# A four-layer attention and feed-forward kernel: first feed-forward and third attention rebuilt, semaphores cleared inside the stage that follows

## The chip, the cores and the metric

The kernel runs on one core of one Trainium2 chip. The metric is device time in microseconds (us) of one execution. The core has five engines with queues of their own: TensorE (PE in the profile; PEld is its weight load), VectorE (DVE), ScalarE (ACT), GpSimd (POOL) and SyncE (SP), which here only issues transfers and clears semaphores.

## The reference

`x` is 16 sequences of 128 tokens with 256 features, and a context of 16 x 128 x 64. Four layers follow each other, each a layer norm, a cross attention, an addition to `x`, then a layer norm, a feed-forward, an addition. The change concerns two of the eight stages.

```python
# layer 0 feed-forward: routes every output feature of a token to 2 of 8 experts
logits = (h @ router_w.T + router_b).reshape(T, O, E)          # O = 256, E = 8
w, sel = top_k(softmax(logits), 2); w = w / sum(w)
...                                                              # c: weights summed over O, per token and expert
expert_out = einsum('th,eoh->teo', h, expert_w) + expert_b
final = einsum('te,teo->to', c, expert_out)

# layer 2 attention: 16 heads, queries of 192 dims turned by position
q_big = einsum('bshk,hkq->bshq', hidden_q @ Wq.T, w_kc_q)        # 192 per head
q_big = apply_rope(q_big); kv_r = apply_rope(kv_c)
scores = einsum('bshq,hqr->bhsr', q_big, W_qr) . einsum('bld,hdr->bhlr', kv_r, W_kr)
out = softmax(scores) @ kv_r, then w_kc_kv and Wo
```

## The kernel before

The eight stages are the entries of `phases`, run in order: `layer0_attn`, `layer0_ffn`, `latent_attn(1)`, `layer1_ffn`, `latent_attn(2)`, `layer2_ffn`, `layer3_attn`, `layer3_ffn`. Every stage is one or two blocks (`nc.Block()`). A block holds one program for each engine, written out in the order in which it runs; engines meet only through semaphores (`wait_ge`, `then_inc`), and at the end of a block all engines wait for each other. `X` stays in on-chip memory all the time, as 16 tiles of 128 tokens x 256 features. After every stage stands one more block in which SP clears that stage's semaphores (`sp.sem_clear`, L2645), 21 to 45 of them.

**layer0_ffn** (called f0 below) goes tile by tile. PE makes 2048 router logits (`logits`, four banks q) and 2048 expert outputs (`outputs`, four banks q), each bank two f32 matmuls of 512 columns (L846) and a bf16 one that adds a bias (L848). ACT copies the logits (`keep`). DVE finds the largest and second largest of eight experts by a net of maxima and minima (`two_largest`, L932 to L953) and keeps their mean in `half`. POOL subtracts `half` (L817), ACT applies a sigmoid (L895), DVE compares the logits with the second largest (L974), POOL multiplies the two (L821), DVE sums over the features (L958) and adds the eight experts one after another to `X` (L964). Buffers are in pairs, most of the tiles run in a loop (`Fori`), and PE works one tile ahead of DVE.

**latent_attn(2)** (a2 below) has two blocks. In the first, the fold, PE multiplies weights with weights: `dm` from W_qr and W_kr (L1121: 32 matmuls), `bf` from w_kc_kv and Wo (L1127), `af` from Wq and w_kc_q (L1149). The second block, `rotary_tiles`, goes over 16 tiles. A head's 192 query dims are two halves (f) of HQ = 96. For each of G8 = 8 groups of two heads, `queries` makes 2 x 2 x 96 rows (L1452), DVE multiplies them with a cosine and a sine table (L1369, L1370), POOL adds (L1346), and `rotated` multiplies with `dm` (L1462), 96 rows in, 64 out, the two heads of a group on different halves of the output. `scores` (L1179), softmax, `turn` (L1470: a transposition), `values` (L1185) and `project` (L1190) of the tile before stand between the groups, in an order that is written by hand in the PE program.

The order of everything is fixed by the text of the kernel. SP's queue issues the weight loads at a stage's start, in the order written. f0's weights come during layer0_attn (`load_f0`); at that stage's end POOL splits the biases into three bf16 parts (`split_bias`), after which SP moves them by six small transfers (L626).

Of the kernel before, what the change touches and what calls it, by code (L numbers as in the profile page):

```python
# [13 lines left out]
P = 128  # L14
# [21 lines left out]
def const_layout():  # L36

    at, off = {}, 0
    for name, n in (("ident", P), ("ones", P), ("group", P), ("below", P), ("causal", P), ("pair", 2),
                    ("cosk", DC), ("sink", DC), ("cosq", 2 * P), ("sinq", 2 * P), ("digits", 4 * DIGITS), ("first", E2)):  # L40
        at[name] = (off, n)
        off += n
    return at, off
# [11 lines left out]
def place_values():  # L55
# [8 lines left out]
    return c  # L64

def const_values():
# [27 lines left out]
    s, k = table(2 * HQ)  # L95
    put("cosq", np.concatenate([k.T[:HQ], k.T[HQ:]], 1), HQ)

    put("sinq", np.concatenate([s.T[HQ:], -s.T[:HQ]], 1), HQ)

# [53 lines left out]
def build(nc, ins, out, xrows, yrows):  # L153
    ctx = ExitStack()
    with ctx:
# [3 lines left out]
        scope, owned = [ctx], []  # L159
# [48 lines left out]
        G = sems("g", "consts x ctx out half kv kvt kvs b w bs b3 one3 ga gb gx0 gx1 gx2 gx3 yg0 yg1 yg2 yg3")  # L208

# [402 lines left out]
        b16 = A.take(2 * N0 // P).rearrange("p (m n) -> p m n", m=2)  # L612
        parts = A.take(3 * N0 // P).bitcast(BF16).rearrange("p (k m n) -> p k m n", k=3, m=2)
        b3 = A.take(N0, 3).bitcast(BF16)
        ones3 = A.take(P // 2, 3).bitcast(BF16)
        AFTER_F0 = A.at

        def load_f0(sp):
            for m, n in enumerate(("b0r", "b0e")):
                sp.dma_start(b16[:, m, :], ins[n].rearrange("a (p n) -> (a p) n", p=P)).then_inc(G["b"], 16)  # L620
            for n, t in (("w0r", rw), ("w0e", ew)):
                sp.dma_start(t, ins[n]).then_inc(G["w"], 16)
            sp.wait_ge(G["bs"], 6)
            for k in range(3):
                for m in range(2):
                    sp.dma_start(b3[k:k + 1, m * N0:(m + 1) * N0].rearrange("a (p n) -> a p n", p=P),  # L626
                                 parts[:, k, m, :]).then_inc(G["b3"], 16)

        def split_bias(pool):
# [3 lines left out]
            pool.wait_ge(G["b"], 32)  # L633
            for k in range(3):
                st(pool.tensor_copy(parts[:, k, :, :], b16))
                st(pool.tensor_tensor(b16, b16, parts[:, k, :, :], ALU.subtract))
# [138 lines left out]
        def layer0_ffn():  # L775
            S = sems("f0", "bn seen mv var rstd xn xT xnT lg lgs net mid sub exps me mask fin ce eo xo pl")
# [5 lines left out]
            xTs = [xnT[:, :, :], A.take(KC * P).rearrange("p (c s) -> p c s", c=KC)]  # L782
            L = [b[:, :, :].rearrange("p h t -> p (h t)").rearrange("p (e o) -> p e o", e=E0) for b in (prb, prT)]
            A0 = Arena()
            EX = [A0.take(N0).rearrange("p (e o) -> p e o", e=E0) for _ in range(2)]
            MS = A0.take(N0).rearrange("p (e o) -> p e o", e=E0)
# [3 lines left out]
            hi1, mid1, lo1, low1, sm, half = (experts(1)[:, 0, :] for _ in range(6))  # L790
            ce = A.take(E0)
# [3 lines left out]

            def steps(eng, body):
                body(0, 0)
                body(1, 1)  # L800
                with eng.Fori(0, (TILES - 4) // 2) as k:
                    for u in range(2):
                        body(2 * k + (2 + u), u)
                body(TILES - 2, 0)
                body(TILES - 1, 1)

            with nc.Block() as block:
                @block.gpsimd
                def _(pool):
                    def body(i, u):  # L810
                        if not last(i, 2):
                            norm_pool(pool, S, i + 2)
                        pool.wait_ge(S["mid"], i + 1)
                        if not (type(i) is int and i < 2):
                            pool.wait_ge(S["ce"], E0 * i - E0)
                        pool.sem_inc(S["pl"], 1)
                        pool.tensor_tensor(EX[u], L[u], bc(half, E0), ALU.subtract).then_inc(S["sub"], 1)  # L817
                        pool.wait_ge(S["mask"], i + 1)
                        pool.wait_ge(S["exps"], i + 1)
                        pool.sem_inc(S["pl"], 1)  # L820
                        pool.tensor_tensor(EX[u], EX[u], MS, ALU.mult).then_inc(S["me"], 1)  # L821

                    norm_pool(pool, S, 0)
                    norm_pool(pool, S, 1)
                    steps(pool, body)

                @block.tensor
                def _(pe):
                    pe.wait_ge(G["w"], 32)
                    pe.wait_ge(G["b3"], 96)  # L830
                    pe.wait_ge(G["one3"], 1)

                    def turn(i):

                        pe.wait_ge(S["xn"], i + 1)
                        if not first(i):
                            pe.wait_ge(S["lgs"], 4 * i - 3)
                        for c in range(KC):
                            t = pe.transpose(ps[:, 0, c * P:(c + 1) * P], xn[:, c * P:(c + 1) * P], ident)
                        t.then_inc(S["xT"], 1)  # L840

                    def maps(i, u, w, m, bank, free, sig):
                        for q in range(4):
                            free(q)
                            for c in range(KC):
                                pe.matmul(ps[:, bank + q, :], xTs[u][:, c, :], w[:, (c * 4 + q) * 512:(c * 4 + q + 1) * 512],  # L846
                                          start=(c == 0), stop=False)
                            t = pe.matmul(ps[:, bank + q, :], ones3, b3[:, m * N0 + q * 512:m * N0 + (q + 1) * 512], start=False, stop=True)  # L848
                            t.then_inc(sig, 1)

                    def logits(i, u):
                        pe.wait_ge(S["xnT"], i + 1)

                        def free(q):
                            if q and not first(i):
                                pe.wait_ge(S["lgs"], 4 * i + (q - 3))
                        maps(i, u, rw, 0, 0, free, S["lg"])

                    def outputs(i, u):
                        def free(q):  # L860
                            if not first(i):
                                pe.wait_ge(S["fin"], E0 * i + (2 * q + 2 - E0))
                        maps(i, u, ew, 1, 4, free, S["eo"])

                    def body(i, u):
                        if not last(i, 1):
                            logits(i + 1, 1 - u)
                        outputs(i, u)
                        if not last(i, 2):
                            turn(i + 2)  # L870

                    turn(0)
                    logits(0, 0)
                    turn(1)
                    steps(pe, body)

                @block.scalar
                def _(act):
                    def columns(i, u):
                        act.wait_ge(S["xT"], i + 1)  # L880
# [1829 lines left out]
```

## Time and profile before

| | before |
|---|---|
| median of 3 runs | 2187.43 us (2185.8 to 2188.16) |
| the profiled execution | 2184.95 us, span 2181.5 us |
| PE busy | 1846.0 us (85%) |
| DVE busy | 1269.7 us (58%) |
| POOL busy | 866.6 us (40%) |
| ACT busy | 765.0 us (35%) |
| TensorE clock granted, mean | 0.892 |

The 3.45 us between the profiled execution's time and its span lie outside what the engines' records cover. A granted clock of 1.00 is TensorE at 2.4 GHz, 0.50 at 1.2 GHz.

### The profile page before, as it was taken

What the parts mean: (1) busy time and instruction counts of PE and PEld (TensorE: products, weight loads), DVE (VectorE), ACT (ScalarE), POOL (GpSimd) and SP (SyncE); (2) the same over time, 40 slices, a digit from 0 to 9 for tenths busy, and PEclk for the clock granted to TensorE, in tenths of its full rate; (3) what the DMA queues carried; (4) which work ended last, traced back from release to release, by engine and by line L of the source; (5) the groups of instructions that cost most, each with busy time, mean ns of one, the idle gap of its engine ahead of it and who ended that gap; (6) DMA issues with size and microseconds to landing.
All of it is one profiled execution on the core that took longest, in us unless ns stands there. A gap on an engine that the chain in (4) does not pass through costs nothing. (4 is left out here: it accounts for less than half of the span.)

```text
span 2181.5 us, 32140 instructions
## 1 busy us (share of the span) xinstructions
PE 1846.0 (85%) x11320; PEld 1243.4 (57%) x11341; DVE 1269.7 (58%) x2611; ACT 765.0 (35%) x2820; POOL 866.6 (40%) x856
## 2 busy tenths in 40 slices
PE   5998989895899995556999999997899979995695
PEld 4663323333777772225888888885555546664472
DVE  5776999995166647991545554443563235555434
ACT  4772221220256643332333333332111125661240
POOL 4663445542064434550555555553000013331345
PEclk8999999996699996556999999997799969996797
DMA  5000000003110000003000000001000000004253
GB/s 223 2 1 1 0 0 0 0 0 95 54 30 2 1 1 1 0 1 135 2 1 2 2 1 2 1 1 60 0 1 0 1 23 2 1 1 169 87 134 123
DMA packets 20743, 63.27 MB, mean 29 GB/s; under 512 B 4701, under 2 KB 13085, under 8 KB 18261
## 3 DMA queue, kind: packets, MB, share of 16 engines
q1 hardware_dynamic: 16228, 49.41, 6.3%
q0 software_dynamic: 4368, 11.93, 2.1%
q8 instruction: 89, 1.46, 0.3%
q14 instruction: 58, 0.47, 0.1%
HBM read 50.95 MB, written 10.35 MB: 28 GB/s over the span
## 5 line engine op out<-in xcount | busy, mean ns | idle before, releaser
L559 ACT ACTIVATE prb<-ps,nmx 128x128 f32<-128x128 f32 x1024 | 361.6, 376 | 97.9 <-DVE nmx L518 97.6
L553 POOL TENSOR_TENSOR prb<-prb,rden 128x512 f32<-128x512 f32 x256 | 265.9, 1039 | 318.3 <-DVE rden L523 318.2
L1346 POOL TENSOR_TENSOR arena<-arena 96x256 f32<-96x256 f32 x256 | 180.7, 725 | 211.7 <-DVE arena L1370 211.0
L559 ACT ACTIVATION_READ_ACCUMULATOR prb<-ps,nmx 128x1 f32 x1024 | 221.4, 216 | 0.0
L527 DVE COPY prT<-ps 128x512 f32<-128x512 f32 x192 | 130.4, 679 | 115.7 <-PE ps L573 114.3
L518 DVE TENSOR_REDUCE nmx<-ps 128x4 f32<-128x512 f32 x256 | 170.9, 679 | 35.3 <-PE ps L1179 34.1
L1369 DVE TENSOR_TENSOR arena<-ps,C 96x512 f32<-96x512 f32 x128 | 87.2, 682 | 162.2 <-PE ps L1452 162.2
L846 PE MATMUL ps<-arena 128*128 128x512 f32 x256 | 133.9, 647 | 27.2 <-DVE X L964 23.3
L573 PE MATMUL ps<-C,prb 128*128 128x128 f32 x768 | 124.0, 285 | 24.0 <-POOL prb L553 13.1
L846 PE MATMUL ps<-arena,xnT 128*128 128x512 f32 x256 | 130.2, 632 | 13.2 <-DVE X L964 9.4
L2068 PE MATMUL ps<-arena 128*128 128x512 f32 x256 | 121.4, 619 | 4.7 <-DVE arena L2205 4.3
L1452 PE MATMUL ps<-xnT,arena 128*96 128x128 f32 x1024 | 121.1, 274 | 0.5 <-ACT xnT L1399 0.5
L1190 PE MATMUL ps<-arena,cT 128*128 128x256 f32 x512 | 121.3, 386 | 0.0
L1452 PE MATMUL ps<-arena 128*96 128x128 f32 x1024 | 121.3, 274 | 0.0
L1452 PEld LDWEIGHTS ps<-arena 128*96 128x96 f32 x1024 | 114.3, 163 | 8.4 <-DVE arena L1370 7.3
L573 PEld LDWEIGHTS ps<-C,prb 128*128 128x128 f32 x768 | 87.2, 144 | 55.4 <-POOL prb L553 35.5
L1452 PEld LDWEIGHTS ps<-xnT,arena 128*96 128x96 f32 x1024 | 113.8, 163 | 7.9 <-DVE arena L1370 5.7
L1190 PEld LDWEIGHTS ps<-arena,cT 128*128 128x128 f32 x512 | 94.5, 192 | 16.1 <-issue 5.0
L821 POOL TENSOR_TENSOR arena<-arena 128x2048 f32<-128x2048 f32 x16 | 73.6, 4601 | 73.4 <-DVE arena L974 73.4
L530 DVE BATCH_NORM_STATS2 ST<-X 128x6 f32<-128x256 f32 x80 | 33.4, 417 | 105.1 <-PEq L1102 94.3
L548 POOL TENSOR_TENSOR RS<-VR,mhalf 128x1 f32<-128x1 f32 x80 | 44.8, 560 | 123.6 <-DVE VR L534 123.5
L2257 POOL MEMSET arena<- 128x1536 f32 x1 | 1.4, 1382 | 226.0 <-POOLq L2641 226.0
(334 smaller groups left out, 3645.9 us busy)
## 6 DMA issues: line engine op xcount, KB each, us to landing
y_rows<-prb SPq DMA_DIRECT2D x47, 128.0 KB, 1.8
arena<-in_ctx_pairs SPq DMA_DIRECT2D x4, 1024.0 KB, 7.9
arena<-in_w3gu SPq DMA_DIRECT2D x1, 4096.0 KB, 13.0
X<-in_x SPq DMA_DIRECT2D x1, 2048.0 KB, 9.3
arena<-in_w0r SPq DMA_DIRECT2D x1, 2048.0 KB, 14.4
arena<-in_w0e SPq DMA_DIRECT2D x1, 2048.0 KB, 19.0
arena<-in_w1o SPq DMA_DIRECT2D x1, 2048.0 KB, 13.0
arena<-in_w1q SPq DMA_DIRECT2D x1, 2048.0 KB, 23.5
```

The costliest lines, as they stand in the source:

```text
L518: dve.tensor_reduce(nmx[:, heads(b)], four(b), AX.X, ALU.max, negate=True).then_inc(S["mx"], 1)
L527: dve.tensor_copy(prT[:, heads(g % 4), :], four(4)).then_inc(S["prTs"], 1)
L553: pool.tensor_tensor(PR[k % 2][:, heads(b), :], PR[k % 2][:, heads(b), :], cols(rden[:, heads(b)], P), ALU.mult).then_inc(S["nrm"], 1)
L559: t = act.activation(PR[k % 2][:, h, :], ps[:, b, (h % 4) * P:(h % 4 + 1) * P], ACT.Exp, bias=nmx[:, h:h + 1], accum_out=sums[:, h:h + 1])
L573: t = pe.transpose(ps[:, 4, h * P:(h + 1) * P], PR[k % 2][:, 4 * b + h, :], ident)
L821: pool.tensor_tensor(EX[u], EX[u], MS, ALU.mult).then_inc(S["me"], 1)
L846: pe.matmul(ps[:, bank + q, :], xTs[u][:, c, :], w[:, (c * 4 + q) * 512:(c * 4 + q + 1) * 512], start=(c == 0), stop=False)
L1190: t = pe.matmul(ps[:, bank, 0:D], cT[:, c * P:(c + 1) * P], w[:, c * D:(c + 1) * D], start=(c == 0), stop=(c == 7))
L1346: pool.tensor_tensor(qr[:, u, f, :, :], qc[:, u, f, :, :], qs[:, u, 1 - f, :, :], ALU.add).then_inc(S["qs"], 1)
L1369: dve.tensor_tensor(qc[:, u, :, :, :], q, tab("cosq"), ALU.mult)
L1452: t = pe.matmul(ps[0:HQ, 4 + g % 2, (2 * f + k) * P:(2 * f + k + 1) * P], af[:, o:o + HQ], XN[p % 2][:, c, :], start=(c == 0), stop=(c == ...
L2068: t = pe.matmul(ps[:, z + j, :], wt[:, c * 1024 + f:c * 1024 + f + P], x[c], start=(c == 0), stop=(c == KC - 1))
```

## The change

There are three parts.

**Clearing.** The block for clearing is gone. `clear_stale(sp)` stands in the SP program of the next stage, after that stage's transfers, and clears the semaphores of the stage before. The semaphores of the last stage are not cleared any more.

```diff
-        for phase in phases:
-            with ExitStack() as layer:
-                owned.clear()
-                phase()
-                with nc.Block() as block:
-                    @block.sync
-                    def _(sp):
-                        for sem in owned:
-                            sp.sem_clear(sem)
+        def clear_stale(sp):
+            for sem in stale:
+                sp.sem_clear(sem)
...
+        with ExitStack() as before:
+            for phase in phases:
+                layer = ExitStack()
+                phase()
+                before.close()
+                before.push(layer)
+                stale[:] = owned
+                owned.clear()
```

On SP, between layer0_attn and the next transfers, there stood before:

```order
L651 UNCONDITIONAL_BRANCH
L2642 UNCONDITIONAL_BRANCH
L2645 ISA x25
L2641 UNCONDITIONAL_BRANCH
L2642 UNCONDITIONAL_BRANCH
L2645 ISA x21
L2641 UNCONDITIONAL_BRANCH
L1103 UNCONDITIONAL_BRANCH
```

and after the change (an ISA is one clear, a branch is a change of block):

```order
L663 UNCONDITIONAL_BRANCH
L811 UNCONDITIONAL_BRANCH
L177 ISA x25
L810 UNCONDITIONAL_BRANCH
L1123 UNCONDITIONAL_BRANCH
```

The clears have moved into f0's own block, and the second set of them stands behind the next stage's transfers.

**f0.** The loop is gone, every tile is written out. PE runs two tiles ahead: logits of tile p and outputs of tile p - 2 alternate bank by bank, the outputs over three banks. POOL subtracts and multiplies no more. DVE makes `GAP` = logit - second largest and `MID` = logit - half, and `min(1e30 * GAP, MID)`, so that the sigmoid of an expert that isn't chosen is zero. ACT takes the sigmoid expert by expert and sums it on the way (`accum_out`), and scales the expert outputs out of PSUM. POOL adds the eight scaled outputs in three steps, DVE adds the result to `X`. The experts' bias is no longer a matmul in each bank but two small ones for each tile, on the summed weights.

```diff
+                    for k in range(TILES):
+                        pool.wait_ge(S["sc"], 4 * k + 4)
+                        t = TS[k % 2]
+                        pool.tensor_tensor(t[:, 0:4, :], t[:, 0:4, :], t[:, 4:8, :], ALU.add).then_inc(S["pl"], 1)
+                        pool.tensor_tensor(t[:, 0:2, :], t[:, 0:2, :], t[:, 2:4, :], ALU.add).then_inc(S["pl"], 1)
+                        pool.tensor_tensor(t[:, 0, :], t[:, 0, :], t[:, 1, :], ALU.add).then_inc(S["sum"], 1)
...
+                    def scaled(k, q):
+                        act.wait_ge(S["eo"], n + 1)
+                        for e in (2 * q, 2 * q + 1):
+                            t = act.activation(TS[k % 2][:, e, :], ps[:, 4 + n % 3, (e % 2) * D:(e % 2 + 1) * D], ACT.Copy, scale=ce[k % 3][:, e:e + 1])
+                    def chosen(k):
+                        for e in range(E0):
+                            t = act.activation(GAP[:, e, :], GAP[:, e, :], ACT.Sigmoid, scale=2.0, accum_out=ce[k % 3][:, e:e + 1])
...
-                        dve.tensor_reduce(ce, EX[u], AX.X, ALU.add).then_inc(S["ce"], E0)
-                            fin(dve.scalar_tensor_tensor(row(X, i), ps[:, 4 + e // 2, (e % 2) * D:(e % 2) * D + D], ce[:, e:e + 1], row(X, i), ALU.mult, ALU.add))
-                        dve.tensor_tensor(MS, L[u], bc(low1, E0), ALU.is_ge).then_inc(S["mask"], 1)
+                        dve.tensor_tensor(GAP, l, bc(low1, E0), ALU.subtract).then_inc(S["gap"], 1)
+                        dve.tensor_tensor(MID, l, bc(half, E0), ALU.subtract).then_inc(S["mid"], 1)
+                        for h in range(2):
+                            r = slice(4 * h, 4 * h + 4)
+                            dve.scalar_tensor_tensor(GAP[:, r, :], GAP[:, r, :], 1.0e30, MID[:, r, :], ALU.mult, ALU.min).then_inc(S["low"], 1)
...
+                    for p in range(TILES + 2):
+                        j = p - 2
+                        for q in range(4):
+                            if p < TILES:
+                                logits(p, q)
+                            if j >= 0:
+                                outputs(j, q)
+                            if q == 0 and j >= 0:
+                                shares(j)
+                            if q == 1 and j >= 0:
+                                biases(j)
+                            if q == 3 and p + 1 < TILES:
+                                rows(p + 1)
```

On DVE, the end of a tile's work in f0 was this (the last rows of the net, then L958, L964, L974; `ps` is PSUM, all else on-chip memory):

```order
L945 TENSOR_TENSOR arena<-arena 128x256
L947 TENSOR_TENSOR arena<-arena 128x256
L949 TENSOR_TENSOR arena<-arena 128x256
L953 TENSOR_SCALAR arena<-arena 128x256
L958 TENSOR_REDUCE arena<-arena 128x8
L964 SCALAR_TENSOR_TENSOR X<-ps,arena,X 128x256 x8
L974 TENSOR_TENSOR arena<-prb,arena 128x2048
```

and is now:

```order
L970 TENSOR_TENSOR arena<-arena 128x256
L972 TENSOR_SCALAR arena<-arena 128x256
L544 BN_STATS ST<-X 128x6
L546 BN_AGGR MV<-ST 128x2
L548 TENSOR_SCALAR VR<-MV 128x1
L978 TENSOR_TENSOR arena<-prb,arena 128x2048
L980 TENSOR_TENSOR arena<-prb,arena 128x2048
L985 SCALAR_TENSOR_TENSOR arena<-arena 128x1024 x2
L554 TENSOR_SCALAR xn<-X,MV,RS 128x256
L942 TENSOR_TENSOR X<-ps,X 128x256
L947 TENSOR_TENSOR X<-arena,X 128x256
```

The eight additions to X and the sum over features have gone from DVE, two subtractions and two selections over all 2048 logits have come.

**a2** (`rotary_attn`). The 96 query dims of a half are cut into 64 and 32. Four heads make three blocks of 128 rows: two blocks hold the 64-dim parts of two heads each, the third the 32-dim parts of all four. So a tile has G6 = 6 groups of 2 x 2 x 128 rows instead of 8 groups of 2 x 2 x 96. `rotated` multiplies each head's part by itself, on a quadrant of the array (64 rows in, 64 out, L1565) or an eighth (32 in, 64 out, L1569). The fold makes the two parts by matmuls that take turns (64 and 32 columns of weights). The tables come by a transfer of their own (`turns`).

```diff
-                        for f in range(2):
-                            pe.wait_ge(S["qs"], 2 * n + f + 1)
-                            for k in range(2):
-                                t = pe.matmul(ps[DC * k:DC * k + DC, 6 + g // 4, (g % 4) * P:(g % 4 + 1) * P], dm[:, f, 2 * g + k, :],
-                                              qr[:, g % 2, f, k, :], start=(f == 0), stop=(f == 1))
+                        pe.wait_ge(S["qs"], 2 * n + 2)
+                        for k in range(2):
+                            i, b = blocks(g)[k]
+                            for f in range(2):
+                                x = qr[:, g % 2, f, k, :]
+                                if b < 2:
+                                    for v in range(2):
+                                        t = pe.matmul(ps[r:r + DC, 6 + b, s], da[DC * v:DC * v + DC, f, 2 * i + b, :], x[DC * v:DC * v + DC, :], start=(early and f == 0), stop=(not early and f == 1))
+                                else:
+                                    for v in range(4):
+                                        t = pe.matmul(ps[r:r + DC, 6 + v // 2, s], db[32 * v:32 * v + 32, f, i, :], x[32 * v:32 * v + 32, :], start=(early and f == 0), stop=(not early and f == 1))
...
+                            pe.matmul(ps[DC * v:DC * v + DC, f, m * DC:(m + 1) * DC], q[:, 0:64], kr[:, h, :], start=True, stop=True)
+                            t = pe.matmul(ps[r:r + 32, 2, (4 * f + i) * DC:(4 * f + i + 1) * DC], q[:, 64:HQ], kr[:, h, :], start=True, stop=True)
```

On PE, from one tile's scores on, the rows of a2 were (the second number of a size is the columns, the first the columns of weights; x counts matmuls):

```order
L1179 MATMUL ps<-KVT,rT 128x128 x16
L1452 MATMUL ps<-xnT,arena 96x128 x24
L1462 MATMUL ps<-arena 64x128 x4
L1470 MATMUL ps<-C,prb 128x128 x4
L1452 MATMUL ps<-xnT,arena 96x128 x8
L1462 MATMUL ps<-arena 64x128 x4
L1470 MATMUL ps<-C,prb 128x128 x4
L1452 MATMUL ps<-xnT,arena 96x128 x8
```

and are now:

```order
L1181 MATMUL ps<-KVT,rT 128x128 x16
L1548 MATMUL ps<-xnT,arena 128x128 x16
L1565 MATMUL ps<-arena 64x128 x8
L1576 MATMUL ps<-C,prb 128x128 x4
L1548 MATMUL ps<-xnT,arena 128x128 x8
L1569 MATMUL ps<-arena 64x128 x16
L1576 MATMUL ps<-C,prb 128x128 x8
L1548 MATMUL ps<-xnT,arena 128x128 x8
```

The first group's queries have moved ahead of the scores, and the rotated part has grown from 4 matmuls a group to 8 or 16.

Smaller edits: `load_f0` splits only the router's bias (three small transfers instead of six, L626), and the constants loaded at the start shrink from 1358 to 846 columns.

## Rows read from the trace of the kernel before

**Rows 1.** Stretches: start:end, length, busy us (records) of PE, PEld, DVE, ACT, POOL, clock, DMA, GB/s.
```profile
170.20:172.50 2.30, 0.00 (x0) 0.00 (x0) 0.00 (x0) 0.00 (x0) 0.00 (x0) 1.00 0.08 7
172.50:525.00 352.50, 304.76 (x672) 104.48 (x672) 321.50 (x416) 72.74 (x97) 166.79 (x48) 0.95 0.00 0
...
1028.00:1509.90 481.90, 472.46 (x4256) 396.45 (x4256) 229.42 (x464) 172.82 (x657) 251.18 (x336) 0.99 0.01 1
...
2177.50:2181.50 4.00, 0.00 (x0) 0.00 (x0) 0.00 (x0) 0.00 (x0) 0.00 (x0) 0.50 0.00 0
```

**Rows 2.** Timeline of DVE, f0's first and one later tile: start us, us, row [idle before].
```profile
187.23 1.23 DVE L932 TENSOR_TENSOR arena<-prb 128x1024 f32<-128x1024 f32 x1 [9.86 <-ACT prb L888]
...
299.09 4.30 DVE L964 SCALAR_TENSOR_TENSOR X<-ps,arena,X 128x256 f32 x8 [0.24 <-DVE arena L958]
303.42 2.29 DVE L974 TENSOR_TENSOR arena<-prT,arena 128x2048 f32<-128x2048 f32 x1
305.63 0.42 DVE L915 BATCH_NORM_STATS2 st<-X 128x6 f32 x1
...
306.53 4.96 DVE L932 TENSOR_TENSOR arena<-prb 128x1024 f32<-128x1024 f32 x1
311.42 1.21 DVE L933 TENSOR_TENSOR arena<-prb 128x1024 f32<-128x1024 f32 x1
...
317.53 2.28 DVE L958 TENSOR_REDUCE arena<-arena 128x8 f32<-128x2048 f32 x1
320.06 4.38 DVE L964 SCALAR_TENSOR_TENSOR X<-ps,arena,X 128x256 f32 x8 [0.25 <-DVE arena L958]
```

**Rows 3.** Timeline of POOL in that later tile.
```profile
305.92 4.50 POOL L821 TENSOR_TENSOR arena<-arena 128x2048 f32<-128x2048 f32 x1 [4.80 <-DVE arena L974]
```

**Rows 4.** Timeline of PE in that tile; x counts records, two for each f32 matmul.
```profile
309.07 0.44 PE L839 MATMUL ps<-C,xn 128*128 128x128 f32 x2
309.99 1.98 PE L846 MATMUL ps<-arena 128*128 128x512 f32 x4 [0.47 <-ACT arena L881]
311.90 0.38 PE L848 MATMUL ps<-arena 3*128 3x512 bf16 x1
312.22 1.99 PE L846 MATMUL ps<-arena 128*128 128x512 f32 x4
```

**Rows 5.** Timeline of PE in one a2 tile (rows in * columns of weights, then rows x columns).
```profile
1199.55 2.06 PE L1179 MATMUL ps<-KVT,rT 64*128 64x128 f32 x32
1201.53 5.48 PE L1452 MATMUL ps<-xnT,arena 128*96 128x128 f32 x48
1206.94 0.66 PE L1462 MATMUL ps<-arena 96*64 96x128 f32 x8
1207.53 0.65 PE L1470 MATMUL ps<-C,prb 128*128 128x128 f32 x4
...
1227.60 1.09 PE L1462 MATMUL ps<-arena 96*64 96x128 f32 x16
1228.63 2.05 PE L1179 MATMUL ps<-KVT,rT 64*128 64x128 f32 x32
```

**Rows 6.** Timeline of PE in layer0_attn, matmuls on 32 rows.
```profile
105.22 1.13 PE L740 MATMUL ps<-arena,xnT 32*128 32x256 f32 x8
106.29 0.63 PE L592 MATMUL ps<-prT,arena 128*32 128x128 f32 x8
```

**Rows 7.** Stretches of folds: L1140 (128 columns of weights), L1121 (96); columns as in group 1.
```profile
564.90:580.00 15.10, 13.91 (x64) 13.72 (x64) 0.00 (x0) 1.16 (x1) 0.00 (x0) 0.50 0.00 0
1000.00:1010.60 10.60, 10.36 (x64) 10.31 (x64) 0.00 (x0) 0.00 (x0) 0.00 (x0) 0.50 1.03 439
```

**Rows 8.** Timelines of SP, ACT and DVE at two block changes.
```profile
166.38 3.80 SPq L626 DMA_DIRECT2D arena<-arena  x6
...
578.84 1.88 ACT L1162 ACTIVATE arena<-ps 128x2048 f32<-128x2048 f32 x1 [14.00 <-PE ps L1140]
...
581.03 0.43 DVE L530 BATCH_NORM_STATS2 ST<-X 128x6 f32<-128x256 f32 x1 [56.19 <-PEq L1102]
```

More of the change, by code:

```diff
@@ L789, in layer0_ffn @@
             hi2, mid2, lo2, low2 = experts(2), experts(2), experts(2), experts(2)
-            hi1, mid1, lo1, low1, sm, half = (experts(1)[:, 0, :] for _ in range(6))
-            ce = A.take(E0)
+            hi1, mid1, lo1, low1, both, half = (experts(1)[:, 0, :] for _ in range(6))
+            ce = [A.take(E0) for _ in range(3)]
+            c8 = A.take(P, E0)
             def bc(ap, n):
                 return ap.rearrange("p (a o) -> p a o", a=1).to_broadcast([P, n, D])
[L798 to L805, printed above, removed]
@@ L807, in layer0_ffn, with _ @@
             with nc.Block() as block:
+                @block.sync
+                def _(sp):
+                    clear_stale(sp)
                 @block.gpsimd
                 def _(pool):
[L810 to L821, printed above, removed]
@@ L851, in logits @@
[L851 to L863, printed above, removed]
@@ L865, in body, with logits @@
[L865 to L875, printed above, removed]
+                    def logits(k, q):
+                        if q == 0:
+                            pe.wait_ge(S["xnT"], k + 1)
+                        if k:
+                            pe.wait_ge(S["lgs"], 4 * k + q - 3)
+                        for c in range(KC):
+                            pe.matmul(ps[:, q, :], XT4[:, k % 4, c, :], rw[:, (c * 4 + q) * 512:(c * 4 + q + 1) * 512], start=(c == 0), stop=False)
+                        pe.matmul(ps[:, q, :], ones3, b3[:, q * 512:(q + 1) * 512], start=False, stop=True).then_inc(S["lg"], 1)
@@ new lines, in outputs, with shares @@
+                    def outputs(k, q):
+                        n = 4 * k + q
+                        if n >= 3:
+                            pe.wait_ge(S["sc"], n - 2)
+                        for c in range(KC):
+                            t = pe.matmul(ps[:, 4 + n % 3, :], XT4[:, k % 4, c, :], ew[:, (c * 4 + q) * 512:(c * 4 + q + 1) * 512], start=(c == 0), stop=(c == KC - 1))
+                        t.then_inc(S["eo"], 1)
+                    def shares(k):
+                        pe.wait_ge(S["cs"], k + 1)
+                        pe.wait_ge(S["xnT"], min(k + 3, TILES))
+                        if k:
+                            pe.wait_ge(S["xp"], k)
+                        pe.matmul(ps[0:E0, 7, 0:P], ce[k % 3], ident, start=True, stop=True).then_inc(S["c8"], 1)
@@ new lines, in _ @@
+                    for p in range(TILES + 2):
+                        j = p - 2
+                        for q in range(4):
+                            if p < TILES:
+                                keep(p, q)
+                            if j >= 0:
+                                scaled(j, q)
+                            if q == 0 and j >= 0:
+                                act.wait_ge(S["c8"], j + 1)
+                                act.activation(c8, ps[0:E0, 7, 0:P], ACT.Copy).then_inc(S["c8s"], 1)
+                        if p + 1 < TILES:
+                            columns(p + 1)
+                        if 1 <= p <= TILES:
+                            chosen(p - 1)
@@ L947, in two_largest @@
                         j = net.go(dve.tensor_tensor(low1, lo1, mid1, ALU.max))
-                        net.need(max(j, m))
-                        n = net.go(dve.tensor_tensor(sm, low1, hi1, ALU.add))
+                        net.need(j)
+                        n = net.go(dve.tensor_tensor(both, low1, hi1, ALU.add))
                         net.need(n)
-                        if not first(i):
-                            dve.wait_ge(S["sub"], i)
-                        dve.tensor_scalar(half, sm, 0.5, None, ALU.mult).then_inc(S["mid"], 1)
@@ L1429, in _ @@
                         if p < TILES:
+                            keys(p, 0)
                             keys(p, 1)
```

488 lines of the change are left out of this document (283 added, 205 removed).

## The prediction

> **What bounds the kernel now.** I read the stretches first, since the page's shares are means over eight stages. In f0 ([rows 1], second line) DVE is busy 321.5 of 352.5 us and PE 304.8; in a2's tiles (third line) PE is busy 472.5 of 481.9 us and DVE 229. Then the timelines of one tile in each. In f0 a tile takes 320.06 - 299.09 = 20.97 us [rows 2], and DVE goes from row to row with no more than 0.25 us of idle time: DVE sets the pace. One row stands out: L932 takes 4.96 us, L933, of the same size and kind, 1.21. POOL's L821 runs from 305.92 to 310.42 [rows 3], and L932 ends 1.07 us after it. So DVE stood still for 3.75 us while POOL worked on on-chip memory. In a2 a tile takes 1228.63 - 1199.55 = 29.08 us, all of it PE [rows 5]. Between stages lie stretches without any work, seven of them, from 1.7 to 3.5 us, 17.7 us together (the first of them is in [rows 1], first line).
>
> **Clearing.** A bare change of block, without clears, costs 581.03 - (578.84 + 1.88) = 0.3 us [rows 8]. The seven empty stretches hold two changes and 21 to 40 clears each; with one change left, 17.7 - 7 x 0.3 = 15.6 us go. Ahead of f0 there is a little more: SP's six small transfers take 3.80 us and end at 170.18 [rows 8], where the empty stretch begins. Three fewer would give 1.9; I take 1.0, as other engines end soon before. After the output has landed there are 4.0 us ([rows 1], last line) with 45 clears; at (2.3 - 2 x 0.3) / 25 = 0.07 us a clear, 3 us go. Sum -19.6 us. The clears now run on SP beside the stage's start. Behind them in SP's queue stands, in the last stage alone, a transfer of rows, which waits for DVE's norms of four tiles anyway; its 26 clears are 1.8 us, the most that could come back. Bounds: -12 if each change keeps 0.7 us more, -20.5. The smaller load of constants (0.26 MB less ahead of the first work) gives 0.7 us.
>
> **f0, DVE.** New work of a tile, at starts' distances [rows 2]: the net 1.14 + 6.11 - 0.33 = 6.9 us (L932 unstretched, L933 to the tile's norm); statistics 0.8; GAP and MID at L974's 2.21 each; a wait 0.1; two selections on 1024 elements, an unseen kind, at L933's 1.14 plus 0.06, 2.4; norm 0.33; two additions to X 0.7. Sum 15.6 us, against 17.2 before without the stall. On top comes POOL. Its three additions handle 1024 + 512 + 256 = 1792 elements, at L821's 4.50 / 2048 = 2.2 ns each 3.9 us. Nearly all of DVE's rows now read two operands in on-chip memory, as L932 does, so DVE loses what POOL takes, less what falls on norm and statistics, about 0.4: 3.5 us. Together 19.1 to 19.2 us. Bounds: 15.6 (no loss) to 20.3 (full loss, 0.8 of waits).
>
> **f0, PE.** A bank of logits costs 312.22 - 309.99 = 2.23 us, one of outputs without bias 1.91 [rows 4]; rows and the wait for their copy 0.92; the two small bias matmuls, by columns 0.23 and 0.46, plus changes of shape 0.3: 1.0. Sum 8.92 + 7.64 + 0.92 + 1.0 = 18.5 us. ACT's L1162 handles 2048 elements in 1.88 us [rows 8]; by that rate 256 take 0.24, with as much again fixed sixteen copies and sigmoids are 7.7 us, the four copies of logits 2.2: about 10 us a tile, hidden below both. So DVE stays the pace at 19.2; PE would hold it at 18.6 if POOL cost nothing. The pipeline is one tile deeper. The first logits are there 187.2 - 172.5 = 14.7 us after the start [rows 2]; DVE's first tile ends 15.1 us later, only then PE gets the third tile's rows, whose logits, now alternating with outputs, take 18; restart after that idle time 2, DVE's third tile 18.9 (no addition yet): the fourth starts at 68.7 us, then 13 x 19.2 = 249.6, less 2.4 (the last two tiles norm nothing), and a tail of 16 (sigmoids 3.5, outputs 6.8, scaling 0.8, POOL 4.2, addition 0.5). That is 332 us against 352.5: **-20.5 us**, between -33 and -7.
>
> **a2, tiles.** Queries: 48 records take 5.41 us [rows 5], 0.113 each; two groups fewer save 32 x 0.115 = 3.67 us, if 128 columns of weights cost no more than 96 (L1179, with 128, holds 0.062). Rotated: 8 records take 0.59 us, 16 take 1.03 [rows 5], so 0.055 a record and 0.15 for a visit; all 64 of a tile 4.47. The 0.055 is half of 0.113: the two heads, on different column halves, run side by side. L1179, on different row halves, has 1.98 / 32 = 0.062: also side by side. The new quadrants use both kinds at once. A group of 64-row parts: 16 x 0.0575 + 0.14 = 1.06 us, four of them 4.24. A group of 32-row parts: 32 records. If only two run side by side, 1.98; if four, 1.06. The nearest row, L740, has (1.07 - 0.14) / 8 = 0.116 for 256 columns on 32 rows [rows 6], two side by side, but it alternates only two row groups. I take the middle, 1.52, two of them 3.0. Rest of the tile 29.08 - 14.69 - 4.47 = 9.92. New tile 11.02 + 4.24 + 3.0 + 9.92 = 28.2 us: -0.9 a tile, **-14 us** in all, between -29 and +1. The Trainium skill (TensorE: Matmul & The Clock Gate, Measured speedup vs the span model) reports 3.07 times for four 32-row tiles; by it the group would take 1.34 us and a2 give 19 us. No row here shows four. Would PE wait? DVE's turns shrink from 16 to 12 rows of 0.6 us a tile, POOL's additions by a quarter, and each of them has one group of PE work (over 2 us) ahead; the two copies of keys are covered by projection and the next tile's first queries (3.7 us). So PE stays the pace.
>
> **a2, fold.** L1121 runs at half clock, 10.36 / 64 = 0.162 us for 96 columns of weights, L1140 0.217 for 128 [rows 7]: 1.7 ns a column. 128 records now, of 64 and 32 columns; none cheaper than 64 columns of data, 0.109: 13.9 us, +3.5. If the parts overlap, -3.5. If every return to a shape costs the visit's 0.14, 0.28 at half clock, 64 returns add 18: +21.5. I take **+12**, between +3.5 and +21.5, since every visit in [rows 5] pays. Nothing hides it: the next matmuls wait in the same queue. The Trainium skill (TensorEngine Tiling, Key Properties) says that changing the tiling mode drains the engine, which speaks against this part; by it the sum would stand at +21.5 here, 2151.5.
>
> **Sum.** -19.6 - 0.7 - 20.5 - 14 + 12 = -42.8, from the profiled execution's 2184.95 us (0.1% below the median shown): 2142 us.
>
> **Rivals.** (a) Slower: quadrants don't run side by side. For it: no row has both halvings at once. Against: each alone does. At 0.115 a record a 64-row group takes 1.98 us, a 32-row one 3.82: a tile 11.02 + 7.9 + 7.6 + 9.92 = 36.5, a2 +119 instead of -14, in all 2275. The point from which it decides: the forecast's rotated part is 0.050 a record over 128 records; at 0.071 the tile grows by 2.7 us and the 42.8 are gone. Chance 0.07. (b) The way DVE and POOL stop each other takes all of f0's gain: POOL's steps are short, and each may wait and make DVE wait in turn. Tile 20.6 and f0 as before: 2162. Against: DVE's own rows are 1.6 us shorter. 0.13. (c) a2 gives nothing and the fold costs 21.5: 2142 + 14 + 9.5 = 2166. 0.15. (d) Clearing gives nothing, since what costs time is the change of block: 2160. Against: the bare change in [rows 8] takes 0.3. 0.05. (e) PE sets f0's pace and four 32-row parts overlap, the fold at +8: 2184.95 - 19.6 - 0.7 - 28.4 - 29 + 8 = 2115. 0.10. The forecast itself, 2125 to 2160: 0.50.
>
> **Range and chances.** 2105 to 2180 holds (b) to (e). A difference under 0.2% is one that a measurement of this kernel can't tell from none. Faster 0.89, the same 0.03, slower 0.08.
>
> **What would show it.** f0 tile near 19.2 us, DVE rows of 1.2 us stretched by POOL's additions; if DVE idles, PE is the pace. a2 tile 28.2 us, L1565 groups of 16 near 1.06, L1569 groups of 32 between 1.06 and 2.0. Fold L1385/L1386 near 22 us. Empty stretches of 0.3 us between stages. Wrong it would be through a2 above all: 16 tiles multiply any error.

## The result, and the profile after

The changed kernel takes 2091.34 us (median of 4 runs, 2088.64 to 2099.96) against 2186.61 us (2185.74 to 2188.16): ratio 0.957, 95% interval 0.954 to 0.960. It is faster by 95 us, where 43 were forecast, and lies below the range (2105). The profiled execution took 2093.78 us with a span of 2092.0 us.

The stretches of the changed kernel (columns as in [rows 1]): f0, the first two kinds of matmul of a2's fold, a2's tiles, the start of f1, the end.

```profile
169.10:500.70 331.60, 290.76 (x672) 105.48 (x672) 297.35 (x352) 150.77 (x481) 173.01 (x64) 0.97 0.00 0
966.50:990.40 23.90, 23.84 (x128) 14.68 (x128) 0.00 (x0) 0.00 (x0) 0.00 (x0) 0.50 0.62 262
1007.80:1431.00 423.20, 415.26 (x4768) 347.88 (x4768) 190.42 (x400) 169.53 (x657) 207.53 (x272) 0.99 0.01 2
790.50:800.50 10.00, 6.07 (x46) 3.93 (x46) 6.10 (x24) 8.09 (x11) 4.82 (x8) 1.00 0.01 2
2088.20:2092.00 3.80, 0.00 (x0) 0.00 (x0) 0.00 (x0) 0.00 (x0) 0.00 (x0) 0.50 0.34 138
```

Set beside [rows 1], f0 is 20.9 us shorter, and a2's tiles 58.7 (481.9 to 423.2), with PE still busy for 98% of them. Taken from the last addition of one stage to the last of the next, the whole span is accounted for (a1 and f1 are the attention and the feed-forward of layer 1):

| part | forecast, us | measured, us |
|---|---|---|
| seven stretches between stages | -16.6 | -16.0 (19.5 to 3.5) |
| end, after the last transfer is issued | -3.0 | -2.8 |
| load of constants | -0.7 | -0.6 |
| f0 | -20.5 | -20.7 |
| a2, fold | +12 | +13.8 |
| a2, tiles | **-14** | **-58.7** |
| a1 and f1 | 0 | -1.9 and -2.0 |
| the other stages | 0 | -0.6 |
| span | -42.8 | -89.5 |

(Outside the span another 1.7 us went: 2184.95 - 2181.5 = 3.45 before, 1.78 now.) The span shrank by 46.7 us more than forecast, and 44.7 of them lie in a2's tiles: they are the miss. One tile on PE, the answer to [rows 5] (x counts records, two for each f32 matmul):

```profile
1158.49 2.06 PE L1181 MATMUL ps<-KVT,rT 64*128 64x128 f32 x32
1160.47 3.84 PE L1548 MATMUL ps<-xnT,arena 128*128 128x128 f32 x32
1164.24 0.68 PE L1565 MATMUL ps<-arena 64*64 64x128 f32 x16
1164.86 0.65 PE L1576 MATMUL ps<-C,prb 128*128 128x128 f32 x4
1165.35 1.95 PE L1548 MATMUL ps<-xnT,arena 128*128 128x128 f32 x16
1167.23 1.10 PE L1569 MATMUL ps<-arena 32*64 32x128 f32 x32
1168.26 1.09 PE L1576 MATMUL ps<-C,prb 128*128 128x128 f32 x8
...
1184.18 2.06 PE L1181 MATMUL ps<-KVT,rT 64*128 64x128 f32 x32
```

Read from start to start, a tile takes 1184.18 - 1158.49 = 25.69 us. A group of 64-row parts takes 1164.86 - 1164.24 = 0.62 us, where the forecast had 1.06, and one of 32-row parts 1168.26 - 1167.23 = 1.03, where it had 1.52. The queries take 3.77 + 4 x 1.88 = 11.3 us (forecast 11.0).

In f0 DVE sets the pace, as [rows 2] has it for before. From one tile's first row to the next one's:

```profile
294.01 1.22 DVE L953 TENSOR_TENSOR arena<-prb 128x1024 f32<-128x1024 f32 x1
...
298.09 0.41 DVE L961 TENSOR_TENSOR arena<-arena 128x256 f32<-128x256 f32 x1
...
299.47 2.45 DVE L966 TENSOR_TENSOR arena<-arena 128x256 f32<-128x256 f32 x1
301.96 1.37 DVE L968 TENSOR_TENSOR arena<-arena 128x256 f32<-128x256 f32 x1
303.37 0.83 DVE L970 TENSOR_TENSOR arena<-arena 128x256 f32<-128x256 f32 x1
...
313.04 1.22 DVE L953 TENSOR_TENSOR arena<-prT 128x1024 f32<-128x1024 f32 x1
```

19.03 us a tile (forecast 19.2). L966, L968 and L970 are equal rows of 256 elements; L961, of that size, takes 0.41. They are 3.4 us longer than that together, while POOL adds the experts' outputs:

```profile
294.11 7.54 POOL L825 TENSOR_TENSOR arena<-arena 128x1024 f32<-128x1024 f32 x1 [5.26 <-ACT arena L908]
301.72 1.34 POOL L827 TENSOR_TENSOR arena<-arena 128x512 f32<-128x512 f32 x1
```

The stop goes both ways: DVE's rows from L953 to L964 run unstretched while L825 waits, and L966 is stretched while L825 works. In the last tile, where DVE is idle, L825 takes 2.34 us instead of 7.54:

```profile
495.71 2.34 POOL L825 TENSOR_TENSOR prb<-prb 128x1024 f32<-128x1024 f32 x1 [10.14 <-ACT prb L908]
```

### The profile page after: what moved, and what is told of

The parts are those of the page before. It is cut to its first block and busy times, and to the rows that moved or that the text cites. A ratio compares the mean times of both kernels' runs of the same rounds, so it can differ in the third digit from the quotient of the medians.

```text
span 2092.0 us, 32803 instructions
## 1 busy us (share of the span) xinstructions
PE 1789.1 (86%) x11917; PEld 1197.1 (57%) x11917; DVE 1206.1 (58%) x2483; ACT 840.9 (40%) x3221; POOL 829.2 (40%) x808
## 5 line engine op out<-in xcount | busy, mean ns | idle before, releaser
L573 ACT ACTIVATION_READ_ACCUMULATOR prb<-ps,nmx 128x1 f32 x1024 | 227.1, 222 | 0.0
L1442 POOL TENSOR_TENSOR arena<-arena 128x256 f32<-128x256 f32 x192 | 135.3, 730 | 182.1 <-DVE arena L1466 182.1
L562 POOL TENSOR_TENSOR RS<-VR,mhalf 128x1 f32<-128x1 f32 x96 | 81.5, 849 | 182.5 <-DVE VR L548 182.4
L851 PE MATMUL ps<-arena 128*128 128x512 f32 x256 | 128.7, 626 | 9.1 <-ACT arena L892 9.1
L859 PE MATMUL ps<-arena 128*128 128x512 f32 x256 | 128.5, 628 | 0.0
L2188 PE MATMUL ps<-arena 128*128 128x512 f32 x256 | 121.3, 619 | 4.7 <-DVE arena L2325 4.3
L1465 DVE TENSOR_TENSOR arena<-ps,arena 128x512 f32<-128x512 f32 x96 | 66.0, 687 | 95.0 <-PE ps L1548 73.1
L544 DVE BATCH_NORM_STATS2 ST<-X 128x6 f32<-128x256 f32 x96 | 40.1, 418 | 111.2 <-PEq L1122 55.0
L1548 PE MATMUL ps<-xnT,arena 128*128 128x128 f32 x768 | 93.2, 276 | 0.5 <-ACT xnT L1494 0.5
L1548 PE MATMUL ps<-arena 128*128 128x128 f32 x768 | 93.2, 276 | 0.0
L1548 PEld LDWEIGHTS ps<-xnT,arena 128*128 128x128 f32 x768 | 89.3, 192 | 2.4 <-ACT xnT L1494 0.7
L1548 PEld LDWEIGHTS ps<-arena 128*128 128x128 f32 x768 | 89.4, 192 | 1.5 <-issue 0.2
L2188 PEld LDWEIGHTS ps<-arena 128*128 128x128 f32 x256 | 50.2, 199 | 57.0 <-issue 50.0
```

The source lines that it names most:

```text
L562: pool.tensor_tensor(RS[:, k:k + 1], VR[:, k:k + 1], mhalf[:, :], ALU.pow).then_inc(S["rstd"], 1)
L573: t = act.activation(PR[k % 2][:, h, :], ps[:, b, (h % 4) * P:(h % 4 + 1) * P], ACT.Exp, bias=nmx[:, h:h + 1], accum_out=sums[:, h:h + 1])
L851: pe.matmul(ps[:, q, :], XT4[:, k % 4, c, :], rw[:, (c * 4 + q) * 512:(c * 4 + q + 1) * 512], start=(c == 0), stop=False)
L859: t = pe.matmul(ps[:, 4 + n % 3, :], XT4[:, k % 4, c, :], ew[:, (c * 4 + q) * 512:(c * 4 + q + 1) * 512], start=(c == 0), stop=(c == KC - 1))
L1442: pool.tensor_tensor(qr[:, u, f, :, :], qc[:, u, f, :, :], qs[:, u, 1 - f, :, :], ALU.add).then_inc(S["qs"], 1)
L1548: t = pe.matmul(ps[:, 4 + g % 2, (2 * f + k) * P:(2 * f + k + 1) * P], af[:, o:o + P], XN[p % 2][:, c, :], start=(c == 0), stop=(c == KC - 1))
```

## The experiments

**1. The clearing alone**, on the kernel before: the new way of clearing in the SP program of each stage but the first, nothing else.

```diff
+                    clear_stale(sp)
...
-                with nc.Block() as block:
-                    @block.sync
-                    def _(sp):
-                        for sem in owned:
-                            sp.sem_clear(sem)
```

> The kernel before with the clearing alone changed. By the stage accounts of the two traces, seven stretches between stages of 19.5 us together become seven of 0.5 (-16.0), the end after the last transfer is 2.8 us shorter, and the first matmuls of f1, which stood at half clock after 3.5 us of idle time, keep the full clock (-1.7): 2166 us, ratio 0.9905 to 0.992. Theory: all of this comes from the clearing, f1's 1.7 us too. Rival: f1's 1.7 us and the 1.9 us that the latent attention of layer 1 lost have another cause in the change (the smaller constants, other addresses in on-chip memory); then f1 takes 169.5 us as before and the sum stays at -18.8. If the change of block itself were the price, nothing would move (2185).

2162.02 us, ratio 0.990 (0.988 to 0.992), the span 22.2 us shorter. Ahead of f0 1.73 us stay empty while SP's six transfers end; in the changed kernel, with three, 0.52. So three transfers are worth 1.2 us (forecast 1.0). f1 takes 167.5 us and a1 288.6, as in the changed kernel (167.5 and 288.8; 169.5 and 290.8 before): both gains come with the clearing. In f1 the first ten records show why. The kernel before:

```profile
820.57 4.95 PE L1665 MATMUL ps<-arena,C 128*128 128x256 f32 x10 [3.51 <-PEq L2641]
```

the clearing alone, and the changed kernel:

```profile
810.50 3.26 PE L1678 MATMUL ps<-arena,C 128*128 128x256 f32 x10 [1.00 <-PEq L1205]
790.53 3.26 PE L1784 MATMUL ps<-arena,C 128*128 128x256 f32 x10 [1.00 <-PEq L1198]
```

Behind 3.51 us of idle time the granted clock was 0.83 over f1's first 10 us, behind 1.00 us it was 1.00 in the changed kernel. So the empty stretch had a second price, in the stage behind it. In a1 the clock is back sooner after the fold (0.93 instead of 0.50 in the second 5 us of the tiles); by what, these runs don't tell.

**2. The order of matmuls inside a rotated group.** Two kernels. In the first all matmuls on one part of the array follow each other:

```diff
-                            for f in range(2):
...
-                                    for v in range(2):
...
+                            for v in range(2 if b < 2 else 4):
+                                for f in range(2):
```

> The changed kernel; in the rotated part of a2 the order inside a group is turned, so that all matmuls on one part of the array stand behind one another (f inside v), with the same matmuls and the same number. Theory A, parts run side by side only when the next matmul lies on another part: a 64-row group of 16 records, 0.61 us now, goes to 0.9 to 1.9; a 32-row group of 32 records, 1.03 now, to 1.5 to 3.7. A tile of 25.69 us grows by 2 to 10 us, the kernel by 35 to 160 us. Theory B, a matmul on a quarter of the array is short by itself (its 0.029 us a record needs no neighbour): groups stay at 0.61 and 1.03, the time at 2091.

2099.09 us, ratio 0.961 (0.958 to 0.964), not to be told from the changed kernel. The groups take 0.62 and 1.10 us, the tile 25.84. In the second the eight matmuls of a 64-row group go round all four quadrants:

```diff
+                                    for kk, v in ((0, 0), (1, 0), (0, 1), (1, 1)):
```

> The changed kernel; in a2's groups of 64-row parts the eight matmuls go round all four quadrants of the array (both heads for one f, then for the other) in place of two quadrants in turn, four matmuls each. Same matmuls, same number. Since the order on one part behind another changed nothing for these groups (0.61 us), the form alone should set the price: 0.61 us again, tile 25.7, 2091 us. Rival: four different quadrants overlap more than two, the group goes to 0.4 or less and the kernel loses 13 us or more.

2095.53 us, ratio 0.959 (0.956 to 0.961); groups 0.60 and 1.03, tile 25.63. The order inside a group makes next to no difference: at most 0.07 us, for a 32-row group, where theory A had 2 to 10 us a tile. That seemed to speak for theory B, that a small matmul is short by itself. The next experiment took it down.

**3. The forms by themselves.** The changed kernel with one more block at the end:

```diff
+                    for i in range(64):
+                        pe.matmul(ps[0:64, 0, 0:P], C[0:64, 0:64], X[0:64, i % 8, 0:P], start=True, stop=True)
+                    for i in range(32):
+                        pe.matmul(ps[0:64, 1, 0:P], C[0:64, 0:64], X[0:64, i % 8, 0:P], start=True, stop=True)
+                        pe.matmul(ps[64:128, 2, 0:P], C[64:128, 0:64], X[64:128, i % 8, 0:P], start=True, stop=True)
...
```

> The changed kernel with one more block at its end, in which TensorE alone works: for each of fourteen forms (rows x columns of weights, 128 columns of f32 data) 64 matmuls of two records behind one another, on one part of the array or on parts in turn, after 128 matmuls that bring the clock up. Known from rows: 128x128 0.115 us a record, 64x128 on halves in turn 0.062, 96x64 on column halves in turn 0.055, 64x64 on two quadrants in turn 0.029, 32x64 on four parts in turn 0.028 to 0.032. Theory B (the form alone sets the price, no neighbour needed): 64x128 on one half 0.06, 128x64 on one half 0.055, 64x64 on one quadrant 0.029, the same as in turn. Theory A (parts run side by side): on one part alone each stays near 0.115 and only turns make it shorter. Turns between 64x64 and 64x32 in one place: if the change of shape costs, 0.14 us more for each change at full clock; if the change of place did it, nothing.

This kernel and the next experiment's ran once each. Its stretches: 64x128 on one half, then on both in turn; 64x64 on one quadrant, on two in turn, on four in turn (columns as in [rows 1]).

```profile
2151.00:2165.00 14.00, 14.00 (x126) 13.91 (x125) 0.00 (x0) 0.00 (x0) 0.00 (x0) 1.00 0.00 0
2165.00:2172.00 7.00, 7.00 (x125) 7.00 (x126) 0.00 (x0) 0.00 (x0) 0.00 (x0) 1.00 0.01 2
2193.90:2207.60 13.70, 13.70 (x126) 13.70 (x127) 0.00 (x0) 0.00 (x0) 0.00 (x0) 1.00 0.01 2
2207.80:2214.60 6.80, 6.80 (x128) 6.80 (x126) 0.00 (x0) 0.00 (x0) 0.00 (x0) 1.00 0.00 0
2214.80:2218.40 3.60, 3.60 (x131) 3.45 (x125) 0.00 (x0) 0.00 (x0) 0.00 (x0) 1.00 0.02 5
```

The same 125 to 131 records in 14, 7 and 3.6 us. A record alone takes 0.11 us on a half and on a quadrant, as on the full array (128 records of 128x128 take 14.4 us in the same block); what shortens it is another part working beside it. So theory A holds in this, and a halving in rows and one in columns multiply: four at once. On two quadrants in turn a record takes 6.8 / 128 = 0.053 us, not the 0.029 that the expectation took for two. That is about the price of four (3.6 / 131 = 0.027), so in a2's 64-row groups all four quadrants work at once, in either order.

**4. How far apart may the parts stand, how many run at once, and what does a change of shape cost?**

```diff
+                        k0, m0, b = [(0, 0, 1), (64, 64, 2)][(i // 4) % 2]
+                        pe.matmul(ps[m0:m0 + 64, b % 8, b // 8 * P:b // 8 * P + P], C[k0:k0 + 64, 0:64], X[k0:k0 + 64, i % 8, 0:P], start=True, stop=True)
...
```

> The changed kernel with another block at its end, where TensorE alone works, with 64 full matmuls between the forms to keep the clock up. (1) 64x64 on two quadrants, 128 records, the part changed after every 1, 2, 4, 8 or 16 matmuls; four quadrants, changed after 2, 4 or 8. Known: on one quadrant 0.109 us a record, two in turn 0.055, four 0.029; yet the order in a2's groups made no difference. Theory: matmuls for another part pass those that still wait for their own part, within some depth, so short runs (2, 4, perhaps 8) cost as little as turns: 7.0 us for two quadrants, 3.7 for four, and long runs go toward 14. Rival: strictly in order, then runs of 2 or more cost toward 10 to 14 us, and the short groups of a2 need another reason. (2) 32x64 on one part, 64 records: 7 us at full clock. Four parts in turn, 128 records: 3.7. Eight parts in turn: 3.7 if no more than four run at once, 1.9 if eight do. (3) Turns of 64x64 and 64x32 in one place, on other columns, and of 128x128 and 64x64, 64 records each: without a price for the change 7, 3.5 to 7 and 7 us; with 0.14 us for each of 32 changes 4.5 us more.

PE alone (start:end, length, busy, clock, DMA, GB/s): 64x64 on two quadrants, changed after every 1, 4, 8, 16 matmuls; four quadrants, after 2 and after 4; 32x64 on four parts, on eight; 128x128 and 64x64 by turns, 66 records.

```profile
2125.80:2132.70 6.90, 6.90 (x129) 1.00 0.00 0
2139.80:2147.50 7.70, 7.70 (x128) 1.00 0.01 2
2147.70:2158.40 10.70, 10.70 (x128) 1.00 0.01 2
2158.60:2171.50 12.90, 12.90 (x133) 1.00 0.01 1
2186.10:2189.50 3.40, 3.40 (x126) 1.00 0.00 0
2189.65:2197.40 7.75, 7.75 (x133) 1.00 0.01 2
2251.60:2255.10 3.50, 3.50 (x128) 1.00 0.02 5
2269.70:2271.60 1.90, 1.90 (x129) 1.00 0.03 9
2368.40:2380.70 12.30, 12.30 (x66) 1.00 0.01 1
```

On two quadrants, runs of 4 matmuls on one part still overlap with the next part's (7.7 us against 6.9), runs of 8 much less (10.7, a miss of the theory's "perhaps 8"), and runs of 16 hardly do (12.9). If matmuls started strictly in their order, the first record on the next part would overlap only the last of the 8 records of a run of 4, and 128 records would take 16 x 7 x 0.109 = 12.2 us; so some start ahead of others that wait for their own part. On four quadrants runs of 2 still cost nothing (3.4 us), but runs of 4 take 7.75: no more than two parts' worth of overlap is left. In a2's groups no more than 2 follow each other on one part in either order, which explains why experiment 2 saw nothing. Eight parts of 32x64 run at once (0.016 us a record). By turns of 128x128 and 64x64, two matmuls take 0.78 us where four records of 0.11 make 0.44: 0.17 us for a change of shape. Turns of 64x64 and 64x32 take 2304.97 - 2304.28 = 0.69 us a pair, 0.13 a change; later in the same stretch, at a clock of 0.50, 2309.92 - 2308.74 = 1.18 us a pair, where four records of 0.215 (64x32 alone at 0.50, in experiment 3) make 0.86: 0.16 a change.

**5. The fold without turns.**

```diff
-                            m, r = 2 * i + pp, 64 * pp + 32 * v
+                            m = 2 * i + pp
                             pe.matmul(ps[DC * v:DC * v + DC, f, m * DC:(m + 1) * DC], q[:, 0:64], kr[:, h, :], start=True, stop=True)
+                    for f in range(2):
+                        for h in range(H):
...
+                            r = 64 * pp + 32 * v
                             t = pe.matmul(ps[r:r + 32, 2, (4 * f + i) * DC:(4 * f + i + 1) * DC], q[:, 64:HQ], kr[:, h, :], start=True, stop=True)
```

> The changed kernel; in a2's fold first all 32 matmuls with 64 columns of weights, then all 32 with 32 columns, in place of turn by turn. Theory: taking turns between the two shapes costs, 128 records take 23.9 us now where 1.7 ns a column (the old fold's rate) and no overlap make 13.9 or less: the fold loses 10 us or more, 2081. Rival: what costs is the number of records (0.187 us each at half clock, whatever the shape next to it): 23.9 us stay, 2091.

2082.22 us, ratio 0.954 (0.952 to 0.957). The same 128 records at the same clock of 0.50, in 5.5 us instead of 23.9:

```profile
970.60:976.10 5.50, 5.48 (x128) 5.18 (x128) 0.00 (x0) 0.00 (x0) 0.00 (x0) 0.50 0.99 423
```

The fold, from its first transfer to the first norm, falls from 49.3 to 36.4 us, 13 of the 18 won, since the later kinds of matmul now wait for their weights (0.28 and 4.17 us idle in this trace; the second wait ends as the transfer of Wq lands). So the parts overlap as long as the shape stays the same (10.4 us for 64 records before, 5.3 for 128 now), and each of the 63 changes of shape costs (23.9 - 5.3) / 63 = 0.30 us at half clock. That price holds two things. In turns no two matmuls overlap: at the forecast's 0.109 us a record 128 of them take 13.9 us, and the remaining 10.0 us are 0.16 a change. This split is an estimate, since no row has one such matmul alone; experiment 4's 0.16 a change at a clock of 0.50 agrees with it. The rest of the 0.30 is the overlap that the turns prevent.

**6. f0 without POOL's additions.** Seven of the eight experts' outputs are left out of the sum.

```diff
-                        pool.tensor_tensor(t[:, 0:4, :], t[:, 0:4, :], t[:, 4:8, :], ALU.add).then_inc(S["pl"], 1)
...
-                        dve.wait_ge(S["sum"], k + 1)
+                        dve.wait_ge(S["sc"], 4 * k + 4)
```

> The changed kernel without POOL's three additions in f0: seven of the eight experts' outputs are left out of the sum, DVE adds the first one alone. Theory: these additions stop DVE for 3.4 us a tile and are the reason that a tile takes 19.03 us; without them DVE's rows are not stretched any more (15.6 us), and PE, 18.3 to 18.6 us a tile, sets the pace: f0 from 331.5 to 319 to 326 us. Rival: DVE's stretched rows are a loss that PE's pace hides already (then f0 stays at 331.5), or DVE's rows stay long for another reason.

2083.57 us, ratio 0.954 (0.952 to 0.957). DVE's rows in that kernel:

```profile
291.71 1.23 DVE L946 TENSOR_TENSOR arena<-prb 128x1024 f32<-128x1024 f32 x1 [2.86 <-ACT prb L891]
...
297.64 0.42 DVE L961 TENSOR_TENSOR arena<-arena 128x256 f32<-128x256 f32 x1
...
310.31 1.23 DVE L946 TENSOR_TENSOR arena<-prT 128x1024 f32<-128x1024 f32 x1 [2.86 <-ACT prT L891]
```

No row is stretched. DVE works 307.44 - 291.71 = 15.7 us a tile and then waits 2.86 us for ACT's copy of the logits, that is for PE: a tile takes 310.31 - 291.71 = 18.60 us, of which PE is idle for 0.98. From f0's first norm to the next stage's first transfer it takes 321.2 us, against 332.0.

**7. A version that uses both**: the grouped fold, and the three additions on DVE.

```diff
-                        pool.tensor_tensor(t[:, 0:4, :], t[:, 0:4, :], t[:, 4:8, :], ALU.add).then_inc(S["pl"], 1)
+                        dve.tensor_tensor(t[:, 0:4, :], t[:, 0:4, :], t[:, 4:8, :], ALU.add).then_inc(S["pl"], 1)
...
```

> The grouped fold, and f0's three additions of scaled outputs moved from POOL to DVE (same arithmetic). DVE does 1024 + 512 + 256 elements in 1.14 + 0.6 + 0.35 = 2.1 us plus 0.2 of waits, and is no longer stretched by 3.4: 15.6 + 2.3 = 17.9 us a tile, under PE's 18.6. So PE sets the pace at 18.6 and f0 takes 322 to 325 us in place of 331.5, in all 2074 us. Rival: DVE's longer chain makes PE or ACT wait at a tile's end (the norm of the tile after next and the copies of logits come later), the tile stays near 19 us and nothing is won over the grouped fold (2082).

2075.14 us, ratio 0.949 (0.947 to 0.951); a tile takes 18.60 us, PE's pace, and f0 324.1 us. Its additions:

```profile
306.09 1.22 DVE L940 TENSOR_TENSOR arena<-arena 128x1024 f32<-128x1024 f32 x1
307.34 0.69 DVE L942 TENSOR_TENSOR arena<-arena 128x512 f32<-128x512 f32 x1
308.07 0.42 DVE L944 TENSOR_TENSOR arena<-arena 128x256 f32<-128x256 f32 x1
```

DVE does them in 2.4 us and loses 3.4 when POOL does them, and the tile is as short as without them (experiment 6). Once more beside the changed kernel on one chip, five runs each:

> The changed kernel once more, to stand beside the next one on the same chip. Nothing but chance should differ: ratio 0.955 to 0.960 to before, 2088 to 2097 us.

> The grouped fold and f0's three additions on DVE, once more. By the stages of its first trace, 12 us less in the fold and 8 to 11 in f0 than the changed kernel on the same chip, so 16 to 22 us less than it in all: ratio to before 0.947 to 0.951. Rival: the two savings partly vanish in the stages behind (the clock of the following stage), then the distance to the changed kernel is under 12 us.

The changed kernel 2093.39 us, ratio 0.958 (0.957 to 0.960); the combined one 2075.48, ratio 0.949 (0.947 to 0.951). It is 18 us below the changed kernel and 110 below the kernel before.

## Why the prediction was wrong

**f0** was right in its working: DVE 15.6 us of its own (measured 15.7 without POOL), 3.5 us lost to POOL (measured 3.4), PE behind it at 18.6 (measured 18.60). Rival (b) and the part of (e) on f0's pace fell. The Trainium skill (SBUF — State Buffer, SBUF: two separate sides) calls what DVE and GpSimd share an exclusive lock; L825's 7.54 us with DVE at work and 2.34 without agree.

**Clearing** was right to 0.8 us where it was counted, in part because two errors offset each other: the seven stretches were 19.5 us from the last addition on, not 17.7, and a change of block costs 0.5 us at these places, not 0.3. Not counted were 3.9 us in a1 and f1. In f1 the first ten records give 1.7 of the 2.0, at the clock that PE keeps behind the shorter stop; in a1 the clock returns sooner, and why stays open. They were missed because the trace was read only between the stages and not in the records behind each gap.

Rival (a), that quadrants don't run side by side, and (c) and (d) fell as well. Rival (e) had the right direction for a2 with a bound that was too narrow.

## What to carry to other kernels

Price small matmuls by the busiest part of the array: count the records that fall on each, and let all else run beside it; halvings in rows and columns multiply. Keep the runs on one part short, at most 2 matmuls where four parts are to work at once. Group matmuls by shape: a change of shape costs 0.13 to 0.17 us, not much less than a lone matmul of two records (0.22), and the overlap on top. When two effects bear on the same matmul, as the two halvings did, ask whether both hold together before pricing it with one. And work that is given to POOL to spare DVE can cost DVE more than doing it.

## What the runs showed of the hardware

- TensorE overlaps two parts also when up to 4 matmuls (8 records) on one part stand in a row: 7.7 us for 128 records against 6.9 in strict turns; with 8 in a row 10.7, with 16 in a row 12.9. Four parts overlap fully with 2 in a row (3.4 us), not with 4 (7.75).
- In experiment 4's block 64 records on a single 32x64 part, without any idle time ahead of them or between, ran at a mean granted clock of 0.62 and took 11.2 us. Full matmuls stood ahead of them, at 1.00, and behind them, at 0.50 in the first 5 us; 129 records on eight such parts kept 1.00:

```profile
2223.40:2234.60 11.20, 11.20 (x64) 0.62 0.00 0
```

- By 0.016 us a record, eight parts would make a2's 32-row groups shorter still. But a2 has two banks for their outputs, and it keeps the two row parts that work at once over the same column half in different banks. Whether more may share a bank was not tried.
